# VectorE splits both query halves behind self attention, with fewer warming matmuls

### Which function is being tuned?

```python
x = res + _attn(q, k, v) @ sa_out_w.T
res = x
mu, var = x.mean(-1, keepdims=True), x.var(-1, keepdims=True)
xn = (x - mu) * rsqrt(var + EPS)
xn = xn * (1.0 + gamma) + beta          # layers 1 and 3: the same with their own shift and scale
q = _rope((xn @ q_w.T).reshape(B, L, N_HEADS, HEAD_DIM))     # rope in layer 2 only
k = _rope((context @ k_w.T).reshape(B, L_ctx, N_HEADS, HEAD_DIM))
ca = _attn(q, k, v) @ ca_out_w.T
```

### What does the change do?

VectorE now does the norm product of the second half before the split of the first half, and then, one wave later, it also splits the second half. GpSimd keeps only the setting of the epsilon constant. The warming matmuls at the end are 8 instead of 14, and 12 instead of 18 in the rotary layer.

```diff
-                           f=NC * self.per, dchain=split, pchain=split, dparts=1, pparts=1, loaded=32 * NG)
+                           f=NC * self.per, dchain=2 * split, pchain=0, dparts=2, pparts=0, loaded=32 * NG)
...
     def pe(self, pe, ready, exps, ocopy):
...
-        keep_warm(p, self.bank[:, 2, :], 18 if self.rope else 14)
+        keep_warm(p, self.bank[:, 2, :], 12 if self.rope else 8)
...
     def dve(self, dve, first, upto, table):
...
             elif k == self.NORM:
                 dve.wait_ge(s["rstd"].sem, s["rstd"].at(c + 1))
                 nc.vector.tensor_tensor(self.h[:, c, :], self.h[:, c, :], self.rstd[:, c, :], ALU.mult).then_inc(s["xn"].sem, 1)
-            elif k == self.PROJ and c == 0:
-                self.n_split = self.split(dve, nc.vector, s["dchain"], self.n_split, c, s["dparts"], table)
-
-    def pool(self, pool, table):
+                if c == 1:
+                    self.n_split = self.split(dve, nc.vector, s["dchain"], self.n_split, 0, s["dparts"], table)
+            elif k == self.PROJ and c == 1:
+                self.n_split = self.split(dve, nc.vector, s["dchain"], self.n_split, 1, s["dparts"], table)
+
+    def pool(self, pool):
         self.p.nc.gpsimd.memset(self.eps[:], EPS[self.layer]).then_inc(self.s["eps"].sem, 1)
-        done = 0
-        for c in range(1, NC):
-            done = self.split(pool, self.p.nc.gpsimd, self.s["pchain"], done, c, self.s["pparts"], table)
...
             if onward:
-                onward.pool(pool, table)
+                onward.pool(pool)
```

### What does the profiler show before the change?

One profiled execution on the slowest core, in us unless ns is written; L12 is line 12 of the kernel. 1 busy time (PEld: TensorE's weight loads), 2 busy tenths in 40 slices (PEclk: granted clock), 3 DMA queues, 4 the chain that ended last, 5 costly groups with the idle time before them and its releaser, 6 DMA issues. The chain is left out here.

```text
span 795.5 us, 15229 instructions; the slowest of 8 cores (787.3 to 795.5 us)
## 1 busy us (share of the span) xinstructions
PE 614.1 (77%) x6075; PEld 374.7 (47%) x6075; DVE 508.9 (64%) x934; ACT 463.8 (58%) x925; POOL 94.9 (12%) x222
## 2 busy tenths in 40 slices
PE   0688749999987977999988886348767767567997
PEld 0545415655574543555556352124444444344766
DVE  3256237678335436678813533999988999699244
ACT  0437316777844632876755464468775677765533
POOL 5004202800001200220000200100000000000010
PEclk9999959999969989999999998557876786779999
DMA  7133660310003173460000056000000000000000
GB/s 234 47 128 82 107 184 1 95 33 2 3 13 119 64 124 124 55 74 1 2 1 2 1 87 186 1 0 1 2 1 1 1 1 1 1 2 1 2 1 7
DMA packets 18072, 35.64 MB, mean 45 GB/s; under 512 B 2316, under 2 KB 13906, under 8 KB 16978
## 3 DMA queue, kind: packets, MB, share of 16 engines
q1 hardware_dynamic: 18002, 34.68, 18.2%
HBM read 26.34 MB, written 8.33 MB: 44 GB/s over the span
## 5 line engine op out<-in xcount | busy, mean ns | idle before, releaser
L1336 DVE TENSOR_REDUCE mpart<-ring 128x1 f32<-128x400 f32 (+2 forms) x352 | 166.8, 528 | 75.1 <-PE ring L1110 74.2
L1284 ACT ACTIVATE prob<-xa_ps 128x512 f32<-128x512 f32 (+1 forms) x256 | 144.2, 595 | 34.7 <-PE xa_ps L1179 33.1
L1110 PE MATMUL ring<-k_st,q_st 128*128 128x400 bf16 (+2 forms) x352 | 92.1, 330 | 16.4 <-ACT q_st L1263 10.2
L1179 PE MATMUL xa_ps<-q_st,k_st 128*128 128x256 bf16 (+1 forms) x512 | 94.8, 277 | 1.6 <-ACT prob L1284 0.7
L2011 ACT ACTIVATE prob<-xa_ps 128x512 f32<-128x512 f32 (+1 forms) x104 | 60.8, 606 | 30.4 <-PE xa_ps L1709 29.4
L1705 PE MATMUL xa_ps<-neg_id,un 128*128 128x128 bf16 (+1 forms) x416 | 49.8, 254 | 36.1 <-ACT prob L2011 36.1
L1928 ACT ACTIVATE un<-s_sb 128x1601 fp8e4<-128x1601 f32 x31 | 47.6, 1536 | 44.4 <-DVE s_sb L2265 44.4
L1190 PE MATMUL xa_ps<-prob,va 128*9 128x128 f32 (+1 forms) x1664 | 66.6, 274 | 0.0
L1263 ACT ACTIVATE q_st<-ring 64x512 bf16<-64x512 f32 x40 | 23.7, 592 | 69.4 <-PE ring L1133 56.8
L1705 PEld LDWEIGHTS xa_ps<-neg_id,un 128*128 128x128 fp8e4 (+1 forms) x416 | 33.7, 116 | 58.7 <-ACT prob L2011 42.3
L2256 DVE MAX8 mpart<-s_sb 128x8 f32<-128x1601 f32 x32 | 56.7, 1814 | 6.0 <-ACT s_sb L1938 6.0
(11 more groups left out here) (376 smaller groups left out, 941.4 us busy)
## 6 DMA issues: line engine op xcount, KB each, us to landing
k_st<-kc_dram SPq DMA_DIRECT2D x24, 300.2 KB, 9.7
table<-in_rope SPq DMA_DIRECT2D x3, 1601.0 KB, 10.4
kc_dram<-k SPq DMA_DIRECT2D x9, 300.0 KB, 5.0
ctx_t<-in_ctxT SPq DMA_DIRECT2D x3, 800.5 KB, 6.5
w<-in_w SPq DMA_DIRECT2D x1, 2048.0 KB, 12.1
w<-in_w SPq DMA_DIRECT2D x1, 1856.0 KB, 8.7
kc_dram<-k SPq DMA_DIRECT2D x9, 200.0 KB, 5.6
w<-in_w SPq DMA_DIRECT2D x1, 1664.0 KB, 9.3
```

Of the source, the lines that this page charges most:

```text
L1110: nc.tensor.matmul(ring_ps[:, r % BANKS, 0:w], p.q_st[:, hf, 2 * t + pl, qt * P:(qt + 1) * P], k_st[:, t, pl, c0:c0 + w], start=True, stop ...
L1179: last = nc.tensor.matmul(out, k_st[:, t, pl, keys], p.q_st[:, :, 2 * t + pl, qt * P:(qt + 1) * P], start=True, stop=True)
L1284: nc.scalar.activation(prob[0:size, s % NPROB, :], x_ps[0:size, s % XBANKS, :], ACT.Exp, scale=HEAD_SCALE).then_inc(g["exp"].sem, 1)
L1336: nc.vector.tensor_reduce(mpart[:, n % 4, row, c:c + 1], ring_ps[:, r % BANKS, 0:chunks[c][1]], AX.X, ALU.max).then_inc(g["red"].sem, 1)
```

### How fast was the old version?

| | |
|---|---|
| median of 3 runs | 797.1 us (797.04 to 797.88) |
| the profiled execution's own time | 797.33 us |
| its span, slowest core (6) | 795.5 us |
| spans of the 8 cores | 787.3 to 795.5 us |
| mean granted TensorE clock, core 6 | 0.884 |
| busy: PE, DVE, ACT, POOL | 77%, 64%, 58%, 12% |

### What did the forecast say?

The last engine to reach each handover's end, or the key transfers, was taken to bound it. 797.1 - 3.3 - 0.2 + 1.2 = 794.8, taken as 795.0 us because another core's gap was only 1.1 us; range 793.0 to 797.6.

### What happened to the run time?

New time over old: 0.9955, so close to no change.

The changed kernel takes 793.65 us (median of 12 runs, 792.74 to 796.87), the kernel before, over more runs on the same chips, 797.55 us (12 runs). The ratio is 0.9955 with a 95% interval of 0.994 to 0.997: faster by 3.6 us, between 2.4 and 4.8.

A forecast was written before the change was run, and what follows sets the result against it.

The forecast's parts named there:

- That the order is the cause: Rotary handover: second half's norm product waits behind seven VectorE operations of the first half's split; put first, about 2.3 us earlier.
- The 3.3 us in the rotary handover: Rotary handover: TensorE comes last, 3.3 us after the key transfers; that wait was forecast as the gain.
- That the key transfers then set the end: Rotary handover: TensorE finishes near 296.7, VectorE's splits near 297.1, so the transfers, landing at 298.7, end it.
- GpSimd against VectorE: Rotary handover: both splits done on VectorE near 297.1 instead of GpSimd's 300.1.
- 0.2 us at the third handover and none at the first: Third handover gains 0.2 us, TensorE's lag behind the transfers; the first gains nothing, since its transfers set the end.
- The clock price of 1.2 us: Rotary cross attention's opening: after about 2 us idle TensorE runs at 1.2 GHz, slowing placing matmuls and first scores; 1.2 us lost.
- The way to the other side: Rotary and last cross attention: TensorE stays at lower clock, costing 5.5 us against 3.5 gained; 799.1 us; slower had chance 0.11.
- the false term: The 1.2 us added for TensorE's lower clock at the opening of the rotary cross attention.

### Why was the prediction right, and where it was off?

The kernel became faster by 3.6 us (ratio 0.9955, 0.994 to 0.997). The main cause is the place of one VectorE operation in the rotary handover, the end of the second layer's self attention, from SyncE's first key transfer to the first transfer of the cross attention that follows. The norm product of the second half stood behind seven operations of the first half's query split. Put ahead of them, it starts 0.3 us before ScalarE's last eviction of the first half instead of 2.2 us after it, and the projection, the evictions, the second split and the warming matmuls behind it all come earlier. The handover fell from 19.7 to 16.4 us on the median of the eight cores.

- **That the order is the cause** was predicted, and runs show it. Two kernels that differ by it alone, both with fewer warming matmuls and GpSimd splitting the second half, have handovers of 20.1 and 17.2 us and take 796.35 and 793.89 us; the intervals of their ratios to before overlap a little (0.9964 to 1.0006 and 0.9935 to 0.9978), so the handovers carry the proof and not the times. With fewer warming matmuls alone the handover was not shorter than before (20.1 us) and the ratio was 0.9985 (0.9964 to 1.0006).
- **What each part is worth** shows best on cores where an engine, not a transfer, ended the handover and the clock had held. Before, TensorE's warming matmuls ended it at 19.6 to 19.7 us (18.6 on one core), 0.25 us behind GpSimd. With fewer of them alone GpSimd ended it at 19.4 and 19.5; with the new order too, at 17.1 to 17.3; with the second split on VectorE as well, VectorE ended it at 16.2 and 16.3. So the order is worth some 2.3 us, the engine 0.9, and fewer warming matmuls alone 0.2. They count once the rest has moved: with order and splits changed and all eighteen kept, TensorE ended it at 17.3 to 17.4 us on three of four such cores.
- **The 3.3 us in the rotary handover** were predicted from the wait behind the key transfers on one core; the medians over eight cores fell by 3.3. The agreement is partly luck, for two reasons. First, on the core that was read the granted clock had fallen to 0.50 during the eighteen warming matmuls, so they took 5.73 us. It fell on three of eight cores (5.05 to 6.59 us; 4.05 where it held). After the change TensorE's idle time before the second projection is 0.48 us instead of 2.86, and the clock falls inside the handover on no core. The Trainium skill, "TensorE: Matmul & The Clock Gate", section "What's actually happening", puts it as "the default state is throttled, and activity releases the throttle"; the trace agrees in part, with a granted clock of 0.50 behind the 2.86 us of idling on three cores, but 1.00 behind the same 2.86 us on the other five. Second, and apart from the clock, the key transfers landed earlier in the trace after the change, 15.9 us behind their issue on the median core against 16.7 before, though nothing in them was changed. In the three other kernels that have the new order and some warming matmuls the handover took 16.7 to 17.7 us.
- **That the key transfers then set the end** was right on six of eight cores. On the other two VectorE's second split ended last; on the traced core it ended at 296.40, the warming matmuls at 296.20, the transfers at about 295.9.
- **GpSimd against VectorE** was put at 3 us (300.1 against 297.1), mixed with the order. Taken apart, the engine is worth 0.7 us on the median handover (17.16 against 16.42 us) and 0.9 where it ends it; the kernel took 793.89 us with GpSimd still splitting the second half. GpSimd needs 3.14 us for the seven operations, VectorE 1.98. The Trainium skill, "GPSIMD Engine Reference", section "Elementwise — side-by-side cycle accounting", has GpSimd 1.96 times as long as VectorE for a far larger addition of 2048 elements; here, at 128 elements, one subtraction takes 427 against 293 ns, 1.46 times.
- **0.2 us at the third handover and none at the first**: measured 0.4 and 0.0, within what the landing of the transfers scatters. With only the rotary handover changed the kernel took 793.88 us, the same as the full change within what the runs resolve.
- **The clock price of 1.2 us is the step that missed.** The prediction let TensorE idle some 2 us, the rotary cross attention open at 1.2 GHz, its six placing matmuls take 1.46 us and its four first scores be slowed likewise. The placing matmuls took 0.83 us on all eight cores, as before, and the stretch to the next key transfers stayed at 164.5 us. TensorE's idle time before that opening is 0.52 to 2.85 us over the cores, about 1.1 on the median one. The clock did fall, but behind the placing matmuls and on four cores only, those that had idled 1.04, 1.08, 1.73 and 2.85 us (a core with 1.21 kept it). Their twelve scores took 4.72 to 5.07 us, and the granted clock over the first 6 us was 0.59 to 0.74 where it had been 1.00 on all cores before. That cost nothing that shows: their stretches took 164.0 to 165.6 us, those of the other four 164.4 to 165.8. A price shows where the opening itself is slow. With no warming matmuls at the end TensorE idled 3.10 to 5.19 us, the placing matmuls took 1.46 us on seven of eight cores (granted clock 0.51 on the traced one), and SyncE's first store of keys in that block came 0.5 us later on the median core. The length of the idling alone does not decide it: with the new order and all eighteen warming matmuls kept, one core idled only 2.23 us and its placing matmuls took 1.46 us, while 2.85 us on a core of the changed kernel left them at 0.83. The stretch as a whole grew by 1.6 us, to 166.1, but it was 165.5 also with the new order and all eighteen warming matmuls kept, so the rest is not shown to be the clock's. Without the false term the sum would have been a saving of 3.5 us; measured 3.6, between 2.4 and 4.8.
- **The way to the other side**, that fewer warming matmuls would cost 5.5 us at the rotary and the last cross attention, did not come. Behind the third handover the granted clock over the first 6 us went from 0.55 to 1.00 over the cores before to 0.54 to 0.76, but the stretch from there to the end took 310.5 us instead of 310.2. With no warming matmuls at all it took 311.7.

Open is a microsecond in the stretch behind the rotary handover: with the new order and all eighteen warming matmuls kept it took 165.5 us rather than 164.5. The clock does not explain it: on the three cores of that run whose granted clock was 1.00 over the first 8 us it was still 165.1 to 165.4 us. Each of these stretches comes from one execution of eight cores, and no run isolates it.

### What carries over to other kernels?

When two halves go through an engine one step apart, look for short operations that other engines wait for standing behind a chain nobody waits for yet, and put the short one first; here that one move was worth some 2.3 us by itself and 2.9 with the slowed clock that went with it. Where several ends lie close (GpSimd 0.25 us ahead of TensorE on the five cores whose clock held, before), cutting one of them alone, as with the warming matmuls, gives nothing until the next one moves too. Count TensorE's idle time before an opening before charging the lower clock to it, and look at what the slowed matmuls hold up: with the change, 0.5 to 2.9 us of idling left the opening fast and no cost showed; with no warming matmuls, 3.1 us and more made it slow and cost at least 0.5 us. Read more than one core and more than the total: the transfers alone landed 0.8 us earlier in one profiled execution than in the other.

### What did the runs show of the hardware?

- A granted clock of 0.50 can arrive after TensorE has resumed: on core 6 before the change it idled until 295.77, ran at 1.00 from 296 to 297, and fell to 0.50 for 298 to 300 in the middle of uninterrupted warming matmuls, back to 1.00 from 301. On five cores with the same 2.86 us of idling it did not fall. After the change it fell on four cores behind the next block's opening instead, where it had held before.
- The name in a wait list can be wrong at a block's end: with fewer warming matmuls alone, 3.1 us were put down to TensorE on core 6, where GpSimd had ended last, at 299.94 against TensorE's 299.85. In the kernel before, cores 2 and 4 name VectorE (2.4 and 3.3 us), whose last instruction had ended over 5 us ahead of the next block; TensorE's had ended 0.25 us ahead of it.
